# Four chained adapter layers on one core: last layer's weight summed per batch in plain fp32, dense transposes, two buffers per load

**Profile.** How to read it: one execution, slowest core, us unless ns; L and a number is a source line. 1 busy time by engine, 2 the same in 40 slices (tenths; PEclk the granted TensorE clock), 3 DMA queues, 4 the chain that set the end, 5 groups by cost and what they waited for, 6 DMA issues and landing times.

```text
span 159.2 us, 2645 instructions
## 1 busy us (share of the span) xinstructions
PE 148.0 (93%) x768; PEld 123.7 (78%) x768; DVE 120.6 (76%) x161; ACT 87.9 (55%) x126; POOL 82.7 (52%) x55
## 2 busy tenths in 40 slices
PE   6796999978998998996999999999999999999993
PEld 6685997857886786875888888888888888888782
DVE  0484768798999799899949995899779985945142
ACT  3543843647774946586270976188527943575320
POOL 5510000342078909773499529970998199880030
PEclk9999999999999999997899999999999999999999
DMA  4875819999999995969999799939992970044003
GB/s 152 269 264 174 273 47 250 334 240 317 232 337 218 208 272 161 253 187 221 221 409 227 166 303 334 183 95 259 374 219 62 248 291 0 0 165 169 0 18 114
DMA packets 37102, 32.89 MB, mean 207 GB/s; under 512 B 2214, under 2 KB 31910, under 8 KB 36070
## 3 DMA queue, kind: packets, MB, share of 16 engines
q1 hardware_dynamic: 36880, 32.51, 78.1%
q0 software_dynamic: 144, 0.27, 0.5%
q10 hardware_dynamic: 70, 0.00, 0.0%
HBM read 30.68 MB, written 2.10 MB: 206 GB/s over the span
## 4 chain that ended last, share of the span: by engine, by line
PE 61%; DVE 20%; DMA 9%; ACT 3%; issue 3%; SPq 2%; POOL 0%; ACTq 0%; DVEq 0%; POOLq 0%
DVE w_t L527 12%; PE ps L707 11%; PE ps L709 10%; PE ps L708 10%; PE ps L715 9%; PE ps_sign L715 7%; PE ps_xt L693 6%; DMA w_raw<-in_L_cond_weight_dram 3%; DMA b_stack<-bias_lo 3%; DMA base_raw<-_L_cond_base_weight_dram 3%; DVE w_lo L515 2%; PE ps_lora L701 2%; PE ps_wt L678 2%; DVE x_lo L520 2%; PE ps_sign L678 1%
## 5 line engine op out<-in xcount | busy, mean ns | idle before, releaser
L320 POOL TENSOR_TENSOR w_lo<-w_t,w_hi 128x1024 fp32r<-128x1024 f32 x26 | 61.9, 2399 | 15.8 <-ACT w_hi L386 15.8
L527 DVE STREAM_TRANSPOSE w_t<-w_raw 128x512 f32<-128x512 f32 x56 | 57.3, 1079 | 1.0 <-DMA w_raw<-in_L_cond_weight_dram 0.9
L520 DVE TENSOR_TENSOR x_lo<-ps_xt,x_hi 128x512 fp32r<-128x512 f32 x32 | 21.9, 684 | 21.1 <-ACT x_hi L378 20.9
L386 ACT ACTIVATE w_hi<-w_t 128x1024 fp32r<-128x1024 f32 x28 | 28.7, 1053 | 11.8 <-DVE w_t L527 11.8
L378 ACT ACTIVATE x_hi<-ps_xt 128x512 fp32r<-128x512 f32 x32 | 19.0, 595 | 29.2 <-PE ps_xt L693 29.1
L707 PE MATMUL ps<-w_hi,x_hi 128*128 128x512 f32 (+1 forms) x64 | 26.1, 408 | 1.9 <-DVE y_n L577 1.4
L709 PE MATMUL ps<-w_hi,x_lo 128*128 128x512 f32 (+1 forms) x64 | 24.7, 385 | 0.0
L708 PE MATMUL ps<-w_lo,x_hi 128*128 128x512 f32 (+1 forms) x64 | 24.6, 385 | 0.0
L693 PEld LDWEIGHTS ps_xt<-ident,x_n 128*128 128x128 f32 x128 | 20.2, 207 | 3.7 <-DVE x_n L571 0.8
L693 PE MATMUL ps_xt<-ident,x_n 128*128 128x128 f32 x128 | 22.0, 296 | 0.4 <-DVE x_n L567 0.2
L335 POOL TENSOR_TENSOR y_n<-y_n,bias 128x512 f32<-128x512 f32 x7 | 9.0, 1292 | 15.4 <-DVE y_n L577 15.4
(11 more groups left out here) (89 smaller groups left out, 230.8 us busy)
## 6 DMA issues: line engine op xcount, KB each, us to landing
w_raw<-in_L_cond_weight_dram SPq DMA_DIRECT2D x64, 256.0 KB, 4.6
mask_raw<-in_mask_Bx4096x_ik_dram SPq DMA_DIRECT2D x8, 1024.0 KB, 6.6
x_n<-in_x_dram SPq DMA_DIRECT2D x8, 256.0 KB, 5.7
out_dram<-y_n SPq DMA_DIRECT2D x7, 256.0 KB, 4.5
base_raw<-_L_cond_base_weight_dram SPq DMA_DIRECT2D x4, 256.0 KB, 4.4
w_raw<-in_L_cond_W_dram SPq DMA_DIRECT2D x4, 256.0 KB, 5.4
b_raw<-in_L_cond_lora_B_w_dram SPq DMA_DIRECT2D x24, 32.0 KB, 4.2
a_raw<-in_L_cond_lora_A_w_dram SPq DMA_DIRECT2D x8, 32.0 KB, 5.1
```

What stands on the lines that cost most here:

```text
L320: nc.gpsimd.tensor_tensor(lo[:, a:e], t_[:, a:e], hi[:, a:e].bitcast(F32), ALU.subtract).then_inc(lo_ok, 1)
L386: nc.scalar.activation(dst[:, a:e], src[:, a:e], ACT.Copy).then_inc(ok, 1)
L520: nc.vector.tensor_tensor(x_lo[spare(l, b)][:], ps_xt[1 - l % 2][:], x_hi[spare(l, b)][:].bitcast(F32), ALU.subtract).then_inc(x_lo_ok[l], 1)
L527: nc.vector.transpose(dst[:, c, :].rearrange("p (k j) -> p k j", j=Q), raw[:].rearrange("p k (j c) -> p c k j", c=C)[:, c]).then_inc(tp, 1)
```

**Old kernel.**

- measured, median of 3: 160.21 us (160.12 to 161.69)
- profiled execution: time, span: 161.27 us, 159.2 us
- PE busy, share of the span: 148.0 us, 93%
- DVE: 120.6 us, 76%
- ACT: 87.9 us, 55%
- POOL: 82.7 us, 52%
- data moved: 32.89 MB, 207 GB/s; the main queue's packets 78.1% of 16 engines

**Computes.**

```python
x = x + (x @ base.T + bias0 + (x @ A[i0[b]].T) @ B[i0[b]].T)      # rank 16
x = x + x @ w1[i1[b]].T                                           # 512 x 512
x = x + x @ w2[i2[b]].T                                           # 512 x 512
x = x + x @ W.T + b3 + (x @ (2 * mask[b] - 1)) * coeff[b]         # 512 x 512
```

**Modification.**

- Layer 3: for each batch and chunk, ScalarE writes `2·coeff·mask - coeff` into PSUM, VectorE adds it to the turned `W` (`m3_add`), and TensorE makes one plain fp32 product with the sum. The sign products, the high and low parts of the layer's input and of `W`, and the scaling of the sign product are gone; the bias is added by VectorE in `y_out`.
- Transposes read blocks of 32 or 128 contiguous features instead of every fourth. For this the inputs of layers 1 and 2 are stored with their blocks reordered. The last layer's transposes stay at every fourth.
- The first adapter factor is loaded in four pieces per batch, zero-padded, and turned by VectorE straight into PSUM (before: four TensorE transposes).
- Two buffers for x, both adapter factors, w1, w2, the mask and the output; the second ones of w1 and the mask are `base_raw` and `w3_raw`.
- The loops are written out; orders on all engines are new; the first low parts of the second factor move from VectorE to GpSimd.

```diff
-            before(sp, a_tp, b)
-            sp.dma_start(a_raw[:], lora_a[bass.ds(i, 1)].rearrange("a r d -> (a r) d")).then_inc(a_ld, 16)
+            before(sp, a_tp, b - 1)
+            rows = lora_a[bass.ds(i, 1)].rearrange("a r (c q j) -> (a r) c q j", c=C, j=Q)
+            for q in range(P // Q):
+                sp.dma_start(a_raw[b % 2][q * Q:q * Q + R], rows[:, :, q]).then_inc(a_ld[b % 2], 16)
...
         def w_turn(dst, raw, b, ld, used, tp, chunks):
             for c in chunks:
                 nc.vector.transpose(dst[:, c, :].rearrange("p (k j) -> p k j", j=Q),
-                                    raw[:].rearrange("p k (j c) -> p c k j", c=C)[:, c]).then_inc(tp, 1)
+                                    raw[b % 2].rearrange("p k (c j) -> p c k j", c=C)[:, c]).then_inc(tp, 1)
...
+        def a_turn(b):
+            nc.vector.transpose(ps_a, a_raw[b % 2][:]).then_inc(a_tp, 1)
...
+        def signs(b, chunks):
+            act.wait_ge(mask_ld[b % 2], 16 * (b // 2 + 1))
+            for c in chunks:
+                before(act, m3_ok, C * b + c - 1)
+                nc.scalar.activation(sign_bank(c), mask_raw[b % 2][:, c], ACT.Identity,
+                                     scale=coeff_two[:, b:b + 1], bias=coeff_neg[:, b:b + 1]).then_inc(cs_ok, 1)
...
+        def m3_add(b, chunks):
+            before(dve, mm[3], b - 1)
+            for c in chunks:
+                dve.wait_ge(cs_ok, C * b + c + 1)
+                nc.vector.tensor_tensor(m3[b % 2][:, c], sign_bank(c), w3_t[:, c], ALU.add).then_inc(m3_ok, 1)
...
         def layer3(b, chunks=range(C)):
-            last = products(ps_31[:], spare(3, b), w3_hi, w3_lo, chunks)
+            pe.wait_ge(x3_copied, b + 1)
+            for c in chunks:
+                pe.wait_ge(m3_ok, C * b + c + 1)
+                last = nc.tensor.matmul(layer3_bank(b), x3_t[b % 2][:, c], m3[b % 2][:, c],
+                                        start=(c == 0), stop=(c == C - 1))
...
-        def step(t):
-            layer3_signs(t - 3)
-            layer3(t - 3)
-            x_turn(1, t - 1)
-            layer2(t - 2)
-            x_turn(0, t)
-            a_turn(t)
-            layer1(t - 1, lambda: x_turn(3, t - 2))
-            layer0(t)
-            x_turn(2, t - 1)
+        for t in range(3, NB):
+            x0_turn(t)
+            layer3(t - 3)
+            x1_turn(t - 1)
+            layer2(t - 2)
+            layer1(t - 1)
+            layer0(t, lambda: x3_turn(t - 2))
+            x2_turn(t - 1)
```

More of the change, by code:

```diff
@@ L62, in adapter_chain @@
         base_lo = sb("base_lo", [P, C, D], F32R)
[L63 to L67, removed]
+        w3_t = sb("w3_t", [P, C, D])
+        m3 = [sb(f"m3_{s}", [P, C, D]) for s in range(2)]
+        w1_own = sb("w1_own", [P, KB, P])
+        w1_raw = [w1_own[:], base_raw[:].rearrange("p c (k j) -> p (c k) j", j=P)]
+        w2_own = [sb(f"w2_own{s}", [P, KB, P]) for s in range(2)]
+        w2_raw = [w2_own[s][:] for s in range(2)]
         w1_t = sb("w1_t", [P, C, D])
@@ L73, in adapter_chain @@
         w2_lo = sb("w2_lo", [P, C, D], F32R)
-        mask_raw = sb("mask_raw", [P, C * D], I32)
-        sign = sb("sign", [P, C, D], F32R)
-        a_raw = sb("a_raw", [R, D])
+        mask_own = sb("mask_own", [P, C, D], I32)
+        mask_raw = [mask_own[:], w3_raw[:].bitcast(I32)]
+        a_raw = [sb(f"a_raw{s}", [P, C, Q]) for s in range(2)]
         lora_at = sb("lora_at", [P, C, 3, 2 * R], F32R)
-        b_raw = sb("b_raw", [3 * Q, KB, R])
-        b_t = sb("b_t", [3 * Q, D])
+        b_raw = [sb(f"b_raw{s}", [3 * Q, KB, R]) for s in range(2)]
+        b_t = sb("b_t", [3 * Q, KB, Q])
         h_stack = sb("h_stack", [P, S], F32R)
         b_stack = sb("b_stack", [P, D], F32R)
[L86 to L90, removed]
+        x0_n = [sb(f"x0_n{s}", [P, D]) for s in range(2)]
+        x_n = [None] + [sb(f"x{l}_n", [P, D]) for l in range(1, 4)]
+        x0_hi = [sb(f"x0_hi{s}", [P, C, S], F32R) for s in range(2)]
+        x0_lo = [sb(f"x0_lo{s}", [P, C, S], F32R) for s in range(2)]
+        x_hi = [None] + [sb(f"x{l}_hi", [P, C, S], F32R) for l in range(1, 3)]
+        x_lo = [None] + [sb(f"x{l}_lo", [P, C, S], F32R) for l in range(1, 3)]
+        x3_t = [sb(f"x3_t{s}", [P, C, S]) for s in range(2)]
+        y_n = [sb(f"y_n{s}", [P, D]) for s in range(2)]
         ps_31 = ps("ps_31", [P, D])
-        ps_sign = ps("ps_sign", [P, D])
         ps_20 = ps("ps_20", [P, D])
@@ L96, in adapter_chain @@
         ps_lora = ps("ps_lora", [P, 512])
-        ps_wt = [ps(f"ps_wt{k}", [P, C, P]) for k in range(2)]
+        ps_wt = [ps(f"ps_wt{k}", [P, C, P]) for k in range(3)]
         ps_h = ps_lora[0:3 * 2 * R, 0:S]
-        ps_at = ps_lora[:, S:S + C * R].rearrange("p (c r) -> p c r", c=C)
+        ps_a = ps_lora[:, S:S + C * Q].rearrange("p (c r) -> p c r", c=C)
+        ps_at = ps_a[:, :, 0:R]
         ids_ld = [sem(f"ids{k}_ld") for k in range(3)]
         coeff_ld = sem("coeff_ld")
+        coeff_ok = sem("coeff_ok")
         bias0_ld = sem("bias0_ld")
@@ L108, in adapter_chain @@
         w3_ld = [sem(f"w3_ld{k}") for k in range(C)]
[L109 to L118, removed]
+        w1_rows_ld = [sem(f"w1_rows_ld{k}") for k in range(C)]
+        w2_rows_ld = [sem(f"w2_rows_ld{k}") for k in range(C)]
+        x_ld = [sem(f"x_ld{s}") for s in range(2)]
+        a_ld = [sem(f"a_ld{s}") for s in range(2)]
+        b_ld = [sem(f"b_ld{s}") for s in range(2)]
+        w1_ld = [sem(f"w1_ld{s}") for s in range(2)]
+        w2_ld = [sem(f"w2_ld{s}") for s in range(2)]
+        mask_ld = [sem(f"mask_ld{s}") for s in range(2)]
+        y_st = [sem(f"y_st{s}") for s in range(2)]
+        y_half_st = [sem(f"y_half_st{h}") for h in range(2)]
         ident_zero = sem("ident_zero")
@@ L130, in adapter_chain @@
         x_tp = [sem(f"x{l}_tp") for l in range(4)]
-        x_hi_ok = [sem(f"x{l}_hi_ok") for l in range(4)]
-        x_lo_ok = [sem(f"x{l}_lo_ok") for l in range(4)]
+        x_hi_ok = [sem(f"x{l}_hi_ok") for l in range(3)]
+        x_lo_ok = [sem(f"x{l}_lo_ok") for l in range(3)]
+        x3_copied = sem("x3_copied")
         x_ok = [None] + [sem(f"x{l}_ok") for l in range(1, 4)]
         mm = [sem(f"mm{l}") for l in range(4)]
-        mm_sign = sem("mm_sign")
+        a_zero = sem("a_zero")
         a_tp = sem("a_tp")
@@ L191, in layer0_bank, with sign_bank @@
-        def layer0_bank(b):
-            return ps_wt[1][:].rearrange("p c o -> p (c o)") if isinstance(b, int) and b == 2 else ps_20[:]
+                return ps_wt[(0, 2, 0, 2)[n % C]][:]
+            if n >= W2:
+                return ps_wt[(0, 1, 2, 0)[n % C]][:]
+            return [ps_wt[0][:], ps_wt[1][:], ps_wt[2][:], ps_31[:].rearrange("p (c o) -> p c o", c=C)][n % C]
+        def sign_bank(c):
+            return flat(ps_wt[(0, 2)[c % 2]])
+        def layer0_bank(b):
+            return flat(ps_wt[1]) if b == 2 else ps_20[:]
@@ new lines, in layer2_bank, with layer3_bank, xt_bank, xh @@
+        def layer2_bank(b):
+            return flat(ps_wt[1]) if b == LAST else ps_20[:]
+        def layer3_bank(b, h=0):
+            if b == LAST:
+                return (ps_31[:], flat(ps_wt[2]))[h]
+            return ps_20[:] if b == LAST - 1 else ps_31[:]
+        def xt_bank(l):
+            return ps_xt[(0, 1, 1, 0)[l]]
+        def xh(l, b):
+            return x0_hi[b % 2] if l == 0 else x_hi[l]
+        def xl(l, b):
+            return x0_lo[b % 2] if l == 0 else x_lo[l]
+        def turned(l, b):
+            return l in (1, 2) and b > 0
@@ L282, in _ @@
[L282 to L291, removed]
+            load_w2(2)
+            load_w1(3)
+            for t in range(3, LAST):
+                load_x(t + 1)
+                load_lora(t + 1)
+                load_w2(t)
+                load_mask(t - 1)
+                load_w1(t + 1)
+                store_y(t - 3)
@@ L292, in _ @@
+            load_w2(LAST)
+            load_mask(LAST - 1)
+            store_y(LAST - 3)
+            load_mask(LAST)
+            store_y(LAST - 2)
+            store_y(LAST - 1)
             for h, (a, e) in enumerate(cols):
                 sp.wait_ge(y_ok, NB + h)
-                sp.dma_start(out[NB - 1, :, a:e], diff[:, a:e]).then_inc(y_st, 16)
-            sp.wait_ge(y_st, 16 * (NB + 1))
+                sp.dma_start(out[LAST, :, a:e], y_n[LAST % 2][:, a:e]).then_inc(y_half_st[h], 16)
+            for s in range(2):
+                sp.wait_ge(y_st[s], 16 * ((LAST - s + 1) // 2))
@@ L297, in _ @@
+            for h in range(2):
+                sp.wait_ge(y_half_st[h], 16)
         @block.gpsimd
@@ L300, in _ @@
             nc.gpsimd.memset(ident[:], 0.0).then_inc(ident_zero, 1)
+            for s in range(2):
+                nc.gpsimd.memset(a_raw[s][:], 0.0).then_inc(a_zero, 1)
             pool.wait_ge(ident_zero, 1)
@@ L314, in add_diag, with w_rest, w1_rest, w2_rest @@
                 pool.wait_ge(ok, k + 1)
[L316 to L326, removed]
+            def w_rest(lo, t_, hi, b, hi_ok, lo_ok, h):
```

(287 more changed lines are left out.)

362 lines of the change are left out of this document (137 added, 225 removed).

**Outcome.** Run time went up by 8.0%.

| | before | after |
|---|---|---|
| measured, median | 160.79 us (160.12 to 161.69) | 175.11 us (173.04 to 176.18) |
| ratio to before, 95% interval | 1 | 1.080 (1.067 to 1.094) |
| profiled execution: time, span | 161.27, 159.2 us | 174.46, 172.7 us |
| mean granted TensorE clock | 0.988 | 0.921 |

The account below looks back on a forecast made before the run. TensorE was taken to bound the steady state, VectorE and DMA close behind. About 12 us saved over eight batches plus a few early, partly eaten by DMA, made 14 us off in all: 146 us, range 138 to 156 us.

Parts of the forecast that it names:

- TensorE's step falls from 16.48 to 15.0 us: Steady state on TensorE: sign products, layer 3's twelve products and small transposes go, four plain fp32 products come; 1.5 us less.
- Four plain fp32 products: Layer 3 on TensorE: assumed to cost as much as four fp32r products of 0.23 us each, 3.7 us a step.
- Dense transposes take roughly 0.6 us: VectorE's eight transposes per batch: dense reading shortens each from 1079 ns to roughly 0.6 us, 3.5 us less a step.
- Strongest way to the other side: VectorE: transposes stay at 1079 ns, it needs about 16.8 us a step, kernel ends near 165 us; slower overall 0.11.
- DMA moves the same megabytes with some more small packets, and this eats part of the gain: Loads: engines nearly full until 120 us, loads can't end much before 125 us, last batch needs some 12 us behind its mask.
- Twelve us over eight batches, and a few more in the early part: Whole kernel: 1.5 us less per TensorE step, plus a few us early, where VectorE's transposes and single-buffered loads stand in the chain.

**Why the prediction was wrong.**

The prediction was 146 us and a gain of 14 us; measured were 175.11 us, 8% slower than before. The main cause is the load of the first adapter factor in four small pieces. SyncE issues all loads in order. The pieces keep it 2.85 us per batch, where one transfer takes 0.35 us, ahead of that step's w1, w2 and mask, and the DMA engines run nearly dry meanwhile (a share of 0.29 over 5 us of a step, 0.13 over 3 us of the next). In the opening, where three of these factors come ahead of the second batch's w1, the first batch's layer 3 started at 51.36 us, against 43.69 us before and 44.35 us with one transfer. With the first factor in one transfer, turned by TensorE, and all else as changed, the ratio to before fell from 1.080 to 0.986, 9.5 points or some 15 us. The pieces added to the old kernel cost it 4.6%. No run issued the pieces from another queue or behind the bulk loads; that the issue time is what they cost rests on these traces, not on a run that changes it alone.

The second cause stands in no step of the computation. Two new tiles of 32 bytes per partition moved every large buffer 64 bytes up, off the multiples of 256 on which they had started. The 512-byte packets that load w1 and w2 then took 47.8 ns instead of 40.5. With the two tiles allocated last, the packets took 40.5 ns again and the ratio fell from 1.080 to 1.038. The old kernel, shifted by an unused 64 bytes and not otherwise touched, lost 4.1%. The Trainium skill, "DMA: Bandwidth & Descriptors", section "How a descriptor splits into AXI transactions", says, in terms of reads, that a descriptor that doesn't start on a multiple of 256 bytes is fetched from the multiple below, and that the unused bytes still cost time on the bus (beats). By its table's way of counting, an estimate, 512 bytes at an offset of 64 take 18 beats for 16. Here it was the targets of writes that moved; the traces agree in direction and show more, 16 to 18%. No run tried another offset, so which multiple matters isn't shown.

With both away the kernel took 152.63 us, 0.949 of before. So the rest of the change was a gain of 8 us, and the two costs, some 9 and 4 points of the ratio, turned it into a loss of 14 us.

Point by point:

- *TensorE's step falls from 16.48 to 15.0 us.* Right in its mechanism, though not reached in the changed kernel, which loaded x 17.0 us apart in the step shown. With both costs away steps of 14.92 us were measured, with 0.35 us in them for the first factor's turning, which that kernel gives back to TensorE. Without it some 14.6 us would be left, an estimate, so the agreement to 0.1 us is in part luck. Four plain fp32 products took 3.63 us where 3.7 was assumed from four fp32r products each.
- *Dense transposes take roughly 0.6 us.* Nearly right: 683 ns, from 1079. The Trainium skill, "SBUF — State Buffer", section "Door 1: The DMA port swizzle (why `[64,N]` ≈ `[32,N]`)", says that reads which cross into a new 16-byte line at each element pay for it; the old transposes read every fourth fp32, and the trace agrees, with 1079 ns against 683 ns.
- *Strongest way to the other side: the transposes stay at 1079 ns and VectorE bounds the step.* It didn't come about: they fell to 683 ns, and VectorE was busy 63% of the span. The slowdown came by another way.
- *DMA moves the same megabytes with some more small packets, and this eats part of the gain.* This is the step that failed. The term was sized by bytes and by when the last load could end, near 125 us; the last packet of w1 and w2 ended at 144.6 us, against 127.5 us before. What the pieces cost was not the packets: all packets of 128 bytes took 1.7 us of the 16 engines. It was the time of the instruction that issues a transfer, on a queue that works in order. The prediction had the DMA engines at a share of 0.93 with hardly any slack, and did not ask how long the queue that feeds them would be held up. The placement's 13 us of DMA time was not in it at all.
- *Twelve us over eight batches, and a few more in the early part.* Mis-sized. A saving per step counts where TensorE bounds the step. With both costs away that was so from about 60 us on; from 40 to 60 us TensorE was busy for only 15.29 us, at a mean granted clock of 0.84. The early part gained nothing: the third batch's layer 3 started at 82.07 us, against 82.41 us before. The measured gain was 8 us, nearly all of it behind that.

Putting layer 1's input ahead of the mask's signs on ScalarE, and ahead of the first sum on VectorE, gave 171.30 us, and TensorE's waits of 14.5 us became 13.8 us of waits for another releaser. So the wait that the trace named was mostly a symptom; whether the order is worth the 2 to 3% between the two kernels stays open. How much of the gain of 8 us came from each of the remaining parts of the change wasn't tried.

**What to carry to other kernels.**

When DMA is nearly full, price a new transfer by the time its issue holds the queue ahead of the bulk loads, not by its bytes: read the issue times of that queue in the trace before cutting a load into pieces. When packets of one size get slower between two kernels, compare where the buffers start, and allocate small tiles behind the large ones. A wait's named releaser is a suspect only; follow the chain until an engine waits for nothing.

**What the runs showed of the hardware.**

- A 64-byte shift of the targets made 512-byte packets 16 to 18% slower (40.5 to 46.9 ns in the old kernel, 40.5 to 47.8 ns in the changed one), with nothing else different in the old kernel. Packets of 2 KB rose less: from 97.8 to 98.3 ns in the changed kernel, and to 102.3 ns in the shifted old one.
- One issue on SyncE took 0.35 us for a 256 KB block of w2 and 0.57 us for an 8 KB piece of 128-byte runs: it doesn't follow the bytes.
- TensorE's granted clock fell to 0.51 on average over 101 to 106 us of the changed kernel, near the 1.2 GHz level, after TensorE had been busy for only 2.49 of the 6 us ahead. So a wait for loads was followed by a stretch at the lower level.
